# Attention to scatter of the second half in fewer expert tiles of an adaLN block with a gated delta rule and a mixture of experts

## The edit

The constants that place the second half's steps are lowered: the normalisation from tile 8 to 6, turn and router from tiles 9 to 12 to tiles 7 to 10, the gates from tile 15 to 14, and with them `SCAT` from 12 to 10. TensorE's second pair of attention products goes from tile 5 to tile 4; the second half of the statistics from tile 6 to 5; the variances from tile 7 to 5. The places are computed in the tile of the rank (now tile 12, before tile 15), not in the next one.

```diff
-    F_ATTEND, F_ROOT, F_TURN, F_GATES = 3, 8, 9, 15
+    F_ATTEND, F_ROOT, F_TURN, F_GATES = 3, 6, 7, 14
     MOVE = 4
     SCAT = F_TURN + 3
...
-                if g in (F_ATTEND, F_ATTEND + 2):
-                    for q in (g - F_ATTEND, g - F_ATTEND + 1):
+                if g in (F_ATTEND, F_ATTEND + 1):
+                    for q in (2 * (g - F_ATTEND), 2 * (g - F_ATTEND) + 1):
                         attend(1, q)
...
                     dve.wait_ge(sem("x1_ready", 1), 2 * (g - F_ATTEND))
-                if g in (F_ATTEND + 1, F_ATTEND + 3):
-                    half = (g - F_ATTEND - 1) * NT // 4
+                    half = (g - F_ATTEND - 1) * NT // 2
                     stats(second_tile, "xn2_ready", range(half, half + NT // 2))
-                if g == F_ATTEND + 4:
+                if g == F_ATTEND + 2:
                     variances()
...
                 if g == F_TURN + 5:
                     sort(1)
+                    sorted_places(1)
                 if g == F_TURN + 6:
-                    sorted_places(1)
-                if g == F_TURN + 7:
                     tiles_experts(1)
                     probability(1)
```

## What the kernel has to compute

```python
x = L0_attn_x                                        # (16, 256, 128)
mod = (_silu(L0_c) @ L0_wmod).reshape(16, 6, 1, -1)  # sa, ca, ga, sb, cb, gb
h = _layernorm(x) * (1 + ca) + sa
x = x + ga * attn(h)       # scan over 256 steps, 16 heads of 8: Sd = a*S; u = v - k.Sd; S = Sd + b*k*u; o = q.S
h = _layernorm(x) * (1 + cb) + sb
route = softmax(h @ router_w + router_b)
e = argmax(route)
y = (_silu(h @ w1[e][:, :512]) * (h @ w1[e][:, 512:])) @ w2[e] * max(route)
out = x + gb * y
```

## Baseline

| what | before |
|---|---|
| median of 3 runs | 651.6 us (651.56 to 652.56) |
| profiled execution: its own time, its span | 651.06 us, 649.5 us |
| busy share of the span: TensorE, VectorE, ScalarE, GpSimd | 56%, 73%, 34%, 49% |
| results placed by GpSimd (line 650) | 46, 976 ns each |
| rows scattered by GpSimd (line 628) | 32, 1111 ns each |
| HBM read, written | 14.21 MB, 10.26 MB, 38 GB/s over the span |

### One profiled run, no edit

The page is one execution under the profiler, slowest core; times in us unless marked ns, Lnnn a source line. Parts: engine busy times, 40 slices in busy tenths (PEclk is TensorE's granted clock), DMA queues, the critical chain, the costliest instruction groups (busy, mean ns, idle before and its releaser), DMA issues.

```text
span 649.5 us, 7465 instructions
## 1 busy us (share of the span) xinstructions
PE 363.0 (56%) x1923; PEld 271.6 (42%) x1923; DVE 477.0 (73%) x1190; ACT 220.0 (34%) x481; POOL 320.8 (49%) x387
## 2 busy tenths in 40 slices
PE   3963350000004175756555568619889729999990
PEld 2321130000004175756555557606666506666560
DVE  6701799999999999999999999654765403446733
ACT  3636522400014554546343222123244303333330
POOL 2000399949976377676599225751212551332221
PEclk9977665555555687777679657859999967999996
DMA  9993196000019000000040000125010111132204
GB/s 229 175 124 42 29 115 67 0 1 1 0 37 351 2 1 2 1 1 1 1 65 1 1 1 1 34 58 103 29 29 26 38 57 29 42 106 70 58 22 141
DMA packets 38984, 33.87 MB, mean 52 GB/s; under 512 B 4272, under 2 KB 33472, under 8 KB 38944
## 3 DMA queue, kind: packets, MB, share of 16 engines
q1 hardware_dynamic: 36448, 28.27, 22.6%
q0 software_dynamic: 2496, 5.13, 2.4%
HBM read 14.21 MB, written 10.26 MB: 38 GB/s over the span
## 4 chain that ended last, share of the span: by engine, by line
DVE 48%; issue 21%; POOL 11%; PE 9%; DMA 6%; ACT 4%; SPq 1%; POOLq 0%; DVEq 0%; ACTq 0%
DVE U L1031 8%; DVE S L1045 8%; POOL sorted_h L628 5%; POOL placed_y L650 5%; PE bank L515 4%; DMA prod_o<-ph 3%; DVE X L993 3%; DVE big L991 3%; DVE p L1038 3%; DVE p L1026 3%; DVE big L967 2%; DVE prod_o L977 2%; PE bank L535 2%; DVE XN L903 1%; DVE K L1135 1%
## 5 line engine op out<-in xcount | busy, mean ns | idle before, releaser
L403 PE MATMUL bank<-prod_o,ID 128*128 128x128 f32 x512 | 86.4, 338 | 180.7 <-POOL prod_o L247 115.9
L403 PEld LDWEIGHTS bank<-prod_o,ID 128*128 128x128 f32 x512 | 80.3, 246 | 182.2 <-POOL prod_o L247 116.5
L242 POOL TENSOR_TENSOR prod_o<-Q,S 128x256 f32<-128x256 f32 x120 | 92.7, 808 | 74.2 <-PE bank L407 65.2
L650 POOL DMA_INDIRECT placed_y<-Q,place x46 | 44.9, 976 | 134.2 <-DVE Q L1203 133.3
L515 PE MATMUL bank<-big,Q 128*128 x184 | 98.8, 634 | 2.7 <-issue 1.8
L754 ACT ACTIVATE p<-S,GAM 128x64 f32<-128x64 f32 x126 | 49.7, 410 | 80.1 <-DVE S L1045 80.1
L833 ACT ACTIVATE S<-bank 128x512 f32<-128x512 f32 x46 | 27.5, 598 | 100.9 <-PE bank L515 81.7
L535 PE MATMUL bank<-big,S 128*128 x368 | 50.6, 281 | 13.4 <-DVE Q L1189 12.8
L1045 DVE TENSOR_REDUCE S<-p 128x64 f32<-128x320 f32 x126 | 57.5, 519 | 0.0
L1031 DVE TENSOR_REDUCE U<-p 128x32 f32<-128x288 f32 x128 | 54.1, 484 | 0.0
L535 PEld LDWEIGHTS bank<-big,S 128*128 128x128 f32 x368 | 45.5, 194 | 15.8 <-issue 15.6
(11 more groups left out here) (201 smaller groups left out, 724.5 us busy)
## 6 DMA issues: line engine op xcount, KB each, us to landing
big<-big SPq DMA_DIRECT2D x16, 384.0 KB, 9.1
big<-in_L_ffn_w_dram SPq DMA_DIRECT2D x1, 4096.0 KB, 13.1
sorted_h<-big SPq DMA_DIRECT2D x2, 1483.5 KB, 15.5
Q<-sorted_h SPq DMA_DIRECT2D x46, 64.5 KB
X<-in_L_attn_x_dram SPq DMA_DIRECT2D x8, 256.0 KB, 4.4
X<-Q SPq DMA_DIRECT2D x32, 64.0 KB, 2.4
K<-placed_y SPq DMA_DIRECT2D x8, 256.0 KB
out_dram<-X SPq DMA_DIRECT2D x8, 256.0 KB
```

The costliest lines, as they stand in the source:

```text
L242: engine.tensor_tensor(slot[:, 0:HD, m, :, :], q, s_, ALU.mult)
L403: pe.matmul(ps, ID[:, :], prod_o[:, k % 2, i, :], start=(i == 0), stop=False, skip_group_check=True)
L650: pool.indirect_dma_start(placed_y[g // NF], bass.IndirectOffsetOnAxis(ap=place[:, g:g + 1], axis=0), YS[:, g % YR, :], None).then_inc(sem ...
```

## A guess before measuring

The prediction took the chain of waits through TensorE in the first half's expert tiles as the bound. From 651.6 us it took 2.4 for a shorter standstill and added 1.2 for the attention: 650.4 us, range 638 to 657.

## On the chip

The edit hardly moved the run time (+0.42%).

The changed kernel took 653.47 us in the median against 651.06 us before, 42 runs each. It is slower, by 2.4 us between the medians and by 2.7 us between the means: the ratio of all runs is 1.0042, with a 95% interval of 1.0029 to 1.0056. The profiled executions were 655.51 us and 651.06 us, but 2.19 us of their difference lie ahead of the expert tiles, where the two programs are the same (the first tile's copy is at 438.35 us against 436.16 us). So all that follows is counted from the first tile's copy.

What follows compares the result with a forecast made beforehand.

Steps and rivals of the forecast that it cites:

- the standstill: During the second half's scatter VectorE and the tile loop stand still twice, 7.83 and 12.53 us, 20.4 us together, remote releaser.
- the same work in fewer tiles only moves it, so I book nothing for the move: Second half's interposed work in the first half's expert tiles: unchanged in amount, so bringing it into fewer tiles was booked at nothing.
- TensorE's 9.74 of 10 busy us in the turn: Stretch from 480 to 490 us in the first half's expert tiles, read as the chain of waits running through TensorE.
- The new wait at the attention: Tile 4: TensorE issues the second pair of attention products where VectorE first adds the first pair; 1.20 us for two additions.
- the standstill moves with the scatter and shrinks a little: Places come three tiles earlier and the standstill moves with them; expected to take 18 us instead of 20.4.
- transfers in each other's way, or the supply of instructions: Two readings of the 20.4 us standstill: scatter's transfers act on other transfers or on instruction supply; prediction couldn't tell which.

## Afterwards

### Why the prediction was wrong

The forecast was 650.4 us, a little faster; the kernel became slower, 653.47 us against 651.06 us in the median. The main cause, shown by the trace and by runs without the scatter: the second half's steps cost 4.7 us more tile time where they stand now (81.5 us instead of 76.8 us from tile 5 to tile 22 when 15 of the 16 scatters are left out of both kernels), and only about half of that comes back because the standstill during the scatter is shorter (17.8 us instead of 20.2 us, in one profiled execution each). Net 2.3 us in the traces, 2.4 to 2.7 us in the timed runs.

**The step that failed: "the same work in fewer tiles only moves it, so I book nothing for the move".** It rested on TensorE's 9.74 of 10 busy us in the turn, and the turn did stay as it was. But the places, the expert numbers and the gates are no stage that TensorE alone fills. Before, the first gate ran on TensorE and ScalarE in the tile in which VectorE computed the places, and the second beside the expert numbers: such a tile took 4.0 to 4.8 us, no more than a tile with a gate alone. After the change the rank and the places follow each other on VectorE in one tile, 6.1 us, in which TensorE waits for VectorE; the expert numbers have the next tile to themselves, 4.2 us, in which TensorE runs at 1.2 GHz for 3.4 us; and all four gates come behind them, 4.8 us each. The same work costs 3.7 us more without any standstill. With only this part changed in the kernel before, and 15 of 16 scatters left out, it was 3.45 us. The forecast had this term at nothing.

With all scatters in place the timed runs don't divide in this way. With only this part changed the kernel took 652.49 us, 1.0009 times before (0.9992 to 1.0026), no clear loss; with only attention and statistics closer it took 655.41 us, 1.0053 times before. So for the changed kernel as a whole the sum of tile time and standstill fits, but how much of its 2.4 to 2.7 us each part is to blame for is open.

**The new wait at the attention, booked at 1.2 us, came out in its size, partly by luck.** With attention and statistics closer alone, and one scatter, the loop cost 1.07 us more. TensorE's timeline after shows the wait that was forecast, for the first pair's addition, and a longer one behind the statistics and the variances, which now share a tile:

```profile
455.53 1.06 PE L535 MATMUL bank<-big,S 128*128 x8
457.65 2.02 PE L422 MATMUL bank<-ph,X 128*128 128x128 f32 x16 [1.07 <-DVE X L1060]
...
468.24 1.15 PE L535 MATMUL bank<-big,S 128*128 x8 [3.14 <-DVE Q L1189]
```

The kernel before has a wait there as well, which is gone after:

```profile
458.07 1.15 PE L535 MATMUL bank<-big,S 128*128 x8 [1.52 <-DVE Q L1189]
```

So the 1.07 us more of the loop are the balance of several waits, and not the one that was forecast.

**That the standstill moves with the scatter and shrinks a little, from 20.4 to 18 us, held for the profiled pair** (18.4 us idle; 17.8 us of cost against 20.2 us). That it is the scatter's doing is shown: with one of the sixteen scatters left in the kernel before, no remote wait is left and it takes 636.7 us instead of 651.95 us. That it must shrink with an earlier scatter is not: with attention and statistics closer, but places and gates at their old distances, the scatter began 67.1 us after the first tile's copy (65.0 us in the changed kernel, 72.1 us before), the standstill cost 21.2 us, and the kernel took 655.41 us, as slow as the changed one. Why it is longer or shorter by 1 to 3 us is open, and so is how much of the 4.7 us it gives back in a given execution.

**What stands still was read only half.** The prediction offered transfers in each other's way, or the supply of instructions. The trace, in which the ends of TensorE's products are modelled, shows finished products that are noticed late. TensorE's and then ScalarE's timeline of the kernel before, in the scatter:

```profile
514.10 1.06 PE L535 MATMUL bank<-big,S 128*128 x8
518.08 1.15 PE L461 MATMUL bank<-GATE,ID 16*128 16x128 f32 x8 [2.93 <-issue]
519.16 2.06 PE L515 MATMUL bank<-big,Q 128*128 x2
```

```profile
535.42 0.60 ACT L833 ACTIVATE S<-bank 128x512 f32<-128x512 f32 x1 [17.39 <-remote]
```

The result of tile 15 ends on TensorE at 515.16 us, and VectorE, idle, copies it at 522.63 us. The product that ends at 521.22 us is what ScalarE's SiLU waits for, and that starts at 535.42 us. In the trace's record TensorE's increments of the semaphores stand at 522.61 and 535.39 us, 7.5 and 14.2 us behind their products, while those of VectorE and ScalarE come at once. They come in a bunch: the increments of five products that end between 519.2 and 526.1 us all stand between 535.35 and 535.53 us, the gate's (line 461) 16.1 us behind its product. The Trainium skill, page "Trainium Kernel Development and Optimization", section "Key Constraints", says that the DMAs of all issuing queues run on the same 16 DMA engines and interleave. That all DMA engines are full is not what holds the loop up here, though: on average they were busy for 0.15 of the time between 510 and 520 us in the trace after. Why the increments come late is open.

**Nothing could be gained by the earlier scatter itself.** In the kernel before, the first tile that needs its rows started 24 us after the scatter's last issue, at its plain pace.

### What to carry to other kernels

Before steps of a side path are moved closer together, ask of each tile which engine still has room for them: two steps on different engines (gates on TensorE and ScalarE, places on VectorE) are cheap in the same tile, two on the same engine are not. Look, too, at what the other engines do meanwhile: here TensorE waited behind the two VectorE steps, and its clock was down to 1.2 GHz in the tile that followed. Pulling a result earlier is worth nothing when its first reader starts long after it. A loop with a standstill whose length changes from kernel to kernel hides effects of its size; leave the standstill's cause out of both kernels, and the effect can be read to some tenths of a microsecond (here two parts of 1.07 and 3.45 us against 4.73 us for both).

### What the runs showed of the hardware

While GpSimd issued sixteen indirect scatters in a row, one every 1.27 us, TensorE's semaphore increments came up to 16.1 us late in the kernel before, with the products themselves done by the trace, and the loop lost 18 to 21 us; with one scatter instead of sixteen no such standstill is left. The scatter of the first half, also sixteen transfers, from 407.65 us on beside the scan, shows no such delay in the trace (TensorE's only three increments of that time came within 0.1 us). What makes the difference was not tried.

After TensorE had waited 2.28 us for VectorE in the tile of the rank and the places, its granted clock was 0.50 (1.2 GHz) for the next 3.4 us, and a pair of products took 2.07 us instead of 1.02.
